# Two more ring tiles for weight chunks in the homes of the rotary tables, and base chunks loaded in order of use

### What does this kernel compute?

```python
def _binary_diff_weight(w, base):
    d = w - base
    coeff = jnp.mean(jnp.abs(d))
    return base + coeff * jnp.sign(d)
# attention: 32 query heads, 8 key/value heads, head width 16, rotary
# embedding on q and k, causal softmax, output projection Wo
x = _layernorm(x + attention(x))
gate, up = x @ W1.T, x @ W3.T          # W1, W3: 1792 x 512, both rebuilt
x = _layernorm(x + (silu(gate) * up) @ W2.T)   # W2 rebuilt
```

### Which lines change?

Two tiles `ring5` and `ring6` are laid over the rotary tables (`cs`, `sn`) and the rotary products (`ra0`, `rb0`), which are also the homes of the bases of chunks 12 and 13. They are each used once, for chunks 5 and 6; from chunk 7 on the five old tiles go around. The loads of bases 7 and 8 no longer stand behind a ring load, those of bases 12 and 13 wait for chunks 5 and 6 to be used, and those of 14, 15 and 16 move from ahead of the attention stages to places between ring loads 13 to 16.

```diff
--- before.py
+++ after.py
@@ -42,7 +42,7 @@
 MROWS = KROWS + 2
 NC = F // P // 2
 CW = 2 * D
-RING = 5
+RING, EARLY = 5, 7
 LAG = 2
 DIFFS_ON_VECTOR = (19, 20)
 WO_AFTER, X_AFTER = 13, 14
@@ -165,11 +165,18 @@
     Ot = at("Ot", [P, Q], F32, parts_at + 4096 + 3 * S * 2)
     ring_at = take(3 * CW * 4)
     ring = [at(f"ring{i}", [P, CW], F32, ring_at + i * CW * 4 if i < 3 else parts_at + 8192 + (i - 3) * CW * 4) for i in range(RING)]
+    ring += [at(f"ring{i}", [P, CW], F32, early + i * CW * 4) for i in range(RING, EARLY)]
     ra.append(at("ra1", [P, S], F32, late_at + 12288))
     rb.append(at("rb1", [P, S], F32, late_at + 14336))
 
     def base(c):
         return (base1, base3)[c // NC][:, c % NC] if c < 2 * NC else base2[:, c % NC]
+
+    def slot(c):
+        return c if c < EARLY else (c - EARLY) % RING
+
+    def uses(c):
+        return 1 if c < EARLY else (c - EARLY) // RING + 2
 
     def signs(c):
         return sg13[:, c] if c < 2 * NC else sg2[:, c % NC]
@@ -235,31 +242,40 @@
             def load_base(c):
                 sp.dma_start(base(c), bs[c]).then_inc(base_in[c], 16)
 
+            def chunk_used(c):
+                sp.wait_ge(sign_out, c + 1)
+                sp.wait_ge(*abs_made(c))
+
             def load_ring(c):
-                if c >= RING:
-                    sp.wait_ge(sign_out, c - RING + 1)
-                    sp.wait_ge(*abs_made(c - RING))
-                sp.dma_start(ring[c % RING][:], ws[c]).then_inc(w_in[c % RING], 16)
+                if c >= EARLY:
+                    chunk_used(c - EARLY if c < EARLY + RING else c - RING)
+                sp.dma_start(ring[slot(c)][:], ws[c]).then_inc(w_in[slot(c)], 16)
 
             for c in range(RING):
                 load_base(c)
                 load_ring(c)
             for c in range(RING, NC):
                 load_base(c)
-            for part, made in enumerate((hi_out, mid_out, lo_out)):
-                send_parts(sp, part, made)
-            for c in range(2 * NC, 2 * NC + 3):
-                load_base(c)
+            send_parts(sp, 0, hi_out)
+            send_parts(sp, 1, mid_out)
+            sp.wait_ge(roped, 4)
+            load_ring(RING)
+            send_parts(sp, 2, lo_out)
+            load_ring(RING + 1)
             sp.wait_ge(projected, 4)
-            for c in range(RING, 3 * NC):
+            load_base(NC)
+            load_base(NC + 1)
+            for c in range(EARLY, 3 * NC):
                 load_ring(c)
-                late = c + 2
-                if late in range(NC, 2 * NC):
-                    load_base(late)
+                late = c + 2 if c < 10 else c + 1
+                if late == 2 * NC - 2:
+                    chunk_used(RING)
+                if late == 2 * NC - 1:
+                    chunk_used(RING + 1)
                 if late == 2 * NC + 3:
                     sp.wait_ge(pick_copied, len(PICKS))
                     sp.wait_ge(q_in, 96)
-                if 2 * NC + 3 <= late < 3 * NC:
+                if late < 3 * NC and c != 10:
                     load_base(late)
                 if c == WO_AFTER:
                     sp.dma_start(woT[:], wo).then_inc(wo_in, 16)
@@ -278,9 +294,9 @@
             pool.memset(expo[:], -0.5).then_inc(filled, 1)
             pool.memset(mk1[:, 0:2 * P], 0.0).then_inc(filled, 1)
             def diff(c):
-                pool.wait_ge(w_in[c % RING], 16 * (c // RING + 1))
+                pool.wait_ge(w_in[slot(c)], 16 * uses(c))
                 pool.wait_ge(base_in[c], 16)
-                pool.tensor_tensor(ring[c % RING][:], ring[c % RING][:], base(c), ALU.subtract).then_inc(diff_out, 1)
+                pool.tensor_tensor(ring[slot(c)][:], ring[slot(c)][:], base(c), ALU.subtract).then_inc(diff_out, 1)
 
             def power(n):
...
```

More of the change, by code:

```diff
@@ L90, in layer @@
     on_turned, on_copied, out_done = sem("on_turned"), sem("on_copied"), sem("out_done")
-    w_in = [sem(f"w_in{i}") for i in range(RING)]
+    w_in = [sem(f"w_in{i}") for i in range(EARLY)]
     base_in = [sem(f"base_in{i}") for i in range(3 * NC)]
@@ L315, in sign_abs @@
                 act.wait_ge(diff_out, c + 1)
-                act.activation(signs(c), ring[c % RING][:], ACT.Sign).then_inc(sign_out, 1)
+                act.activation(signs(c), ring[slot(c)][:], ACT.Sign).then_inc(sign_out, 1)
                 if c not in ABS_ON_VECTOR:
                     act.wait_ge(sign_out, c + 1)
-                    act.activation(ring[c % RING][:], ring[c % RING][:], ACT.Abs,
+                    act.activation(ring[slot(c)][:], ring[slot(c)][:], ACT.Abs,
                                    accum_out=asum[:, c // NC, c % NC:c % NC + 1]).then_inc(abs_out[0], 1)
@@ L470, in abs_sum @@
                     dve.wait_ge(diff_out, c + 1)
-                    dve.tensor_reduce(asum[:, c // NC, c % NC:c % NC + 1], ring[c % RING][:], AX_X, ALU.add,
+                    dve.tensor_reduce(asum[:, c // NC, c % NC:c % NC + 1], ring[slot(c)][:], AX_X, ALU.add,
                                       apply_absolute_value=True).then_inc(abs_out[1], 1)
@@ L643, in diff @@
             def diff(c):
-                dve.wait_ge(w_in[c % RING], 16 * (c // RING + 1))
+                dve.wait_ge(w_in[slot(c)], 16 * uses(c))
                 dve.wait_ge(base_in[c], 16)
                 dve.wait_ge(diff_out, c)
-                dve.tensor_tensor(ring[c % RING][:], ring[c % RING][:], base(c), ALU.subtract).then_inc(diff_out, 1)
+                dve.tensor_tensor(ring[slot(c)][:], ring[slot(c)][:], base(c), ALU.subtract).then_inc(diff_out, 1)
             low(0)
```

### What does the profiler show before the change?

The page is one execution under the profiler, slowest core; times in us unless marked ns, Lnnn a source line. Parts: engine busy times, 40 slices in busy tenths (PEclk is TensorE's granted clock), DMA queues, the critical chain, the costliest instruction groups (busy, mean ns, idle before and its releaser), DMA issues.

```text
span 180.6 us, 3192 instructions; the slowest of 8 cores (177.9 to 180.6 us)
## 1 busy us (share of the span) xinstructions
PE 161.3 (89%) x1204; PEld 118.2 (65%) x1204; DVE 137.7 (76%) x292; ACT 110.5 (61%) x152; POOL 55.8 (31%) x35
## 2 busy tenths in 40 slices
PE   7896998998499989989899877999999999999960
PEld 7755885644235445445445356899999999888840
DVE  4066596687638889889737798969999999999262
ACT  1102046697987999999986696458659644454000
POOL 8200235991186855647665002000000000000011
PEclk9999999999958999999999999999999999999997
DMA  5999999999999888999992030000000000000003
GB/s 122 209 259 319 335 332 326 277 220 331 289 335 252 255 240 301 266 308 303 324 337 110 0 101 17 4 0 0 0 4 0 0 4 4 0 0 0 0 0 116
DMA packets 9999, 28.45 MB, mean 157 GB/s; under 512 B 1280, under 2 KB 3328, under 8 KB 9856
## 3 DMA queue, kind: packets, MB, share of 16 engines
q1 hardware_dynamic: 9264, 27.79, 50.9%
q10 hardware_dynamic: 720, 0.46, 1.2%
HBM read 26.94 MB, written 0.52 MB: 152 GB/s over the span
## 4 chain that ended last, share of the span: by engine, by line
PE 65%; ACT 13%; DMA 7%; DVE 6%; issue 5%; SPq 1%; POOL 1%; POOLq 0%; ACTq 0%; DVEq 0%
PE PS L941 11%; PE PS L942 11%; PE PS L943 11%; DMA wqT<-wq 7%; PE PS L737 6%; ACT sg L316 5%; ACT Pt L372 5%; PE PS L715 4%; PE PS L762 4%; PE PS L847 4%; PE PS L822 3%; PE PS L811 3%; PE PS L796 3%; PE PS L723 2%; PE PS L812 1%
## 5 line engine op out<-in xcount | busy, mean ns | idle before, releaser
L283 POOL TENSOR_TENSOR ring<-ring,base 128x1024 f32<-128x1024 f32 x19 | 44.6, 2355 | 30.0 <-DMA ring<-ws 23.6
L546 DVE CUSTOM_DVE_ANT_0 masked<-PS,mk 128x256 bf16<-128x256 f32 (+1 forms) x64 | 33.1, 547 | 11.4 <-PE PS L762 11.3
L941 PE MATMUL PS<-XH,WH 128*128 128x256 f32 x112 | 31.8, 284 | 0.4 <-DVE XL L660 0.4
L942 PE MATMUL PS<-XL,WH 128*128 128x256 f32 x112 | 31.7, 283 | 0.0
L943 PE MATMUL PS<-XH,WL 128*128 128x256 f32 x112 | 31.7, 283 | 0.0
L591 DVE SCALAR_TENSOR_TENSOR base<-sg,coef,base 128x1024 f32<-128x1024 int8 x21 | 27.7, 1328 | 0.0
L289 POOL TENSOR_TENSOR rstd<-var,expo 128x1 f32<-128x1 f32 x4 | 2.7, 667 | 76.7 <-DVE var L636 76.7
L622 DVE TENSOR_TENSOR WL<-base,WH 128x1024 fp32r<-128x1024 f32 x21 | 25.4, 1212 | 0.0
L423 ACT ACTIVATE WH<-base 128x1024 fp32r<-128x1024 f32 x21 | 21.9, 1053 | 4.9 <-DVE base L591 3.6
L372 ACT ACTIVATE Pt<-PS 128x768 f32<-128x768 f32 (+1 forms) x24 | 20.2, 879 | 3.0 <-PE PS L812 2.8
L941 PEld LDWEIGHTS PS<-XH,WH 128*128 128x128 f32 x112 | 21.5, 192 | 0.6 <-issue 0.6
(11 more groups left out here) (89 smaller groups left out, 260.4 us busy)
## 6 DMA issues: line engine op xcount, KB each, us to landing
base<-bs SPq DMA_DIRECT2D x21, 512.0 KB, 11.0
ring<-ws SPq DMA_DIRECT2D x21, 512.0 KB, 7.1
xT<-xt SPq DMA_DIRECT2D x2, 512.0 KB, 7.9
wqT<-wq SPq DMA_DIRECT2D x2, 512.0 KB, 13.7
woT<-wo SPq DMA_DIRECT2D x1, 1024.0 KB, 10.2
Qs<-parts SPq DMA_DIRECT2D x6, 128.0 KB, 8.1
y<-x SPq DMA_DIRECT2D x1, 512.0 KB, 8.3
out<-y SPq DMA_DIRECT2D x2, 256.0 KB, 2.1
```

What stands on the lines that cost most here:

```text
L283: pool.tensor_tensor(ring[c % RING][:], ring[c % RING][:], base(c), ALU.subtract).then_inc(diff_out, 1)
L546: least = dve.tensor_tensor_reduce(masked[:, n % 2, c], PS[:, n % 2, c], mk1[:, S - keys:S], -1.0, -MASKED, ALU.add, ALU.min, negM[:, g % ...
L941: pe.matmul(to, sH, mH, start=first, stop=False)
L942: pe.matmul(to, sH, mL, start=False, stop=False)
```

### How long did it take before?

| what | value |
|---|---|
| time, median of 3 runs | 181.79 us |
| profiled execution, its own time | 183.0 us |
| its span on the slowest core (core 4) | 180.6 us |
| spans of the 8 cores | 177.9 to 180.6 us |
| busy: TensorE / VectorE / ScalarE / GpSimd | 161.3 / 137.7 / 110.5 / 55.8 us |
| chain that ended last: TensorE / ScalarE / DMA / VectorE | 65% / 13% / 7% / 6% |
| granted clock of TensorE, mean on core 4 | 0.975 |
| moved by DMA | 28.45 MB |

### Faster or slower?

Change in run time: +0.48%.

The kernel after took 182.97 us in the median of 20 runs, the kernel before 181.78 us in its 20 runs beside it; the ratio is 1.0048, with a 95% interval of 1.0025 to 1.0071. A small but real loss. In some executions, of every kernel here, cores are granted a clock near 0.83 or one core comes late (three of the 20 of the kernel after, the highest 198.73 us, and most of those of the experiments), so the ratio leaves such executions out, and the experiments are read from the cores at 0.95 and above.

The account below looks back on a forecast made before the run. From about 36 to 105 us the chain of waits was taken to run through ScalarE and TensorE, not GpSimd. With 0 removed and 0 added on that path, it predicted 181.7 us, range 180.9 to 182.6.

Parts of the forecast that it names:

- The early tiles close GpSimd's gap of 7.47 us before chunk 5: Before chunk 5, GpSimd's subtraction starts near 41.5 instead of 48.93 us; its sign pass, about 10 us later, does not move.
- The head start of the early tiles is gone by chunk 12: Load queue: from chunk 12 on, a ring load waits for the same chunk as before, so the lead is gone.
- A base between the late ring loads delays what follows by 1.7 to 2.0 us: Late load queue: base 14 goes ahead of ring load 14; 512 KB at 257 to 300 GB/s, 1.7 to 2.0 us.
- The delay fits into the slack: Subtractions to sign passes: slack 4.3 us at chunk 14, about 10 us at chunk 17; both hold the delay, 0 added.
- The strongest way to a slower kernel: Late attention: base 14, projection weights and ring load 14 land late; chunk 14 misses its sign pass by 1.5 us; 183.3 us.
- Everything after 114 us stays: After attention, from 114 us to the end: the loads stay as they are, as do those before 24 us.

### Why was the prediction wrong?

It forecast 181.7 us and no change, with 0.57 on "within 0.3%" and 0.19 on slower by more; measured were 182.97 us against 181.78 us, a ratio of 1.0048.

**The main cause.** The change moved the base loads of chunks 14 to 16 from ahead of the attention stages into the queue behind ring load 13. There the queue is full, at 301 GB/s with a DMA share of 0.92, so that GpSimd's last subtraction, that of chunk 18, ended on average 4.53 us after the coefficient was taken (the mean absolute difference that the weights are rebuilt with), where it had ended after 1.55. By then VectorE rebuilds the first two weight chunks, ahead of the normalisations of the last two attention heads, which TensorE waits for; that of the last one is called the last head below. A rebuilding pass and a subtraction exclude each other: the two passes took 4.58 to 5.98 us instead of 2.55 to 4.58. From the coefficient to the first gate matmul the mean over the cores went from 17.50 to 18.51 us. With the same loads and the last two subtractions cut to one column each it was 17.60 us and the two passes took 2.48 us on every core; with the bases early again and the new tiles kept, 17.67 us over ten cores; with the bases moved late and no new tiles, 18.40 us over eight; with the two subtractions made to coincide with the two passes in the old kernel, 20.46 us. Over the full length of the kernel, against the kernel before on the same chip, the collision made by hand cost 2.96 us (± 0.44), the late bases alone 0.87 (± 0.63) on one chip and 0.41 (± 0.85) on another, and the cut subtractions 0.04 (± 0.35).

**Point by point.**
- *The early tiles close GpSimd's gap of 7.47 us before chunk 5 but shorten nothing, since ScalarE never waits for a subtraction.* Right as to the time. The gap shrank to 3.57 us instead of closing, because the load of chunk 5 still had to land; that subtraction started at 43.99 us, not near 41.5. Its sign pass came 8.8 us after the old end, not 10. The sign passes kept 0.0 us of idle time before them, and the time from the first query projection to the coefficient was 79.6 us before and 79.4 after.
- *The head start of the early tiles is gone by chunk 12.* Right, and more than that: with all tiles taken, the queue moved 98 GB/s for the 10 us from 57 us on, where the kernel before moved 258 GB/s.
- *A base between the late ring loads delays what follows by 1.7 to 2.0 us.* Too small. That priced one base of 512 KB. Three of them stand in a full queue ahead of chunks 17 and 18, while one other base, that of chunk 18 or 19, moved behind the ring load in question; the last of those subtractions ended 3.0 us later against the coefficient.
- *The delay fits into the slack, 4.3 us at the sign pass of chunk 14 and about 10 us at that of chunk 17, so nothing is added to the path.* This is the step that failed. The slack was measured to ScalarE's sign pass alone, the subtraction's consumer, and to that it held. GpSimd's neighbour on VectorE was left out, a term put at nothing without a reason. The trace of before shows it: the subtraction of chunk 18 ran at 95.69 to 98.05 us on the slowest core, the coefficient came at 96.52, and the two passes took 3.61 us there against 2.55 on a core where GpSimd ended earlier. That collision was there before and cost nothing, because TensorE reached the last head 6.93 us after the coefficient anyway. VectorE's own way there is the pair of passes plus 1.98 us (5.69 gives 7.67, 5.98 gives 7.96, and 6.79, with the collision put in by hand, 8.77), so it fits as long as the pair stays under 4.95 us and the third pass is not held as well: the longest pair of before, 4.58, was 0.37 us from the edge. With only the bases late, a held third pass of 2.94 us gave 7.57 us to the last head behind a pair of 3.93.
- *The strongest way to a slower kernel is chunk 14 missing its sign pass, 183.3 us.* That the price came near is chance; the mechanism did not happen: ScalarE waited for no subtraction.
- *Everything after 114 us stays.* Right: from the first gate matmul to the end it was 66.6 us before and 66.5 after.
- *TensorE's clock, which the forecast did not mention.* About half of the 1.01 us lies between the last head and the first gate matmul, 11.07 us after and 10.57 before. There TensorE, after longer waits, also had less clock: 0.71 granted in 104 to 108 us on the slowest core after, between the levels of 1.2 and 2.4 GHz, where the slowest core of before had 1.00; the first two matmuls of the last projection took 1.75 us instead of 1.14. With the two subtractions cut, most of it was gone: 10.67 us. Over all runs, counting cores at a clock of 0.95 or more, the 17 that reached the last head 7.5 us or more after the coefficient took 10.91 us or more from there. The tie is not strict: of the 31 that still took 6.93 us to the last head, five took 11.01 to 11.21 us behind it (one in the kernel after, two with the bases early again), and all five are among the ten that had come to the coefficient fastest, in 78.5 or 78.6 us from the first query projection. What sets the clock there stays open.

**What stays open.** The 1.01 us between coefficient and feed-forward come from one execution of each kernel, and that of the kernel after was a long one: the mean of its core spans, 179.4 us, is the highest of the 19 executions in which all its cores ran above 0.94 (178.7 in the mean). So the 1.01 us may be too much, and that they are close to the 0.87 us that the ratio of 1.0048 makes on 181.78 us may be partly chance. What the change cost is best taken from the ratio, and how it comes about from the experiments. The change also put bases 17 to 20 one ring load further back, and no run moved bases 14 to 16 without them. The new tiles with the old order of the bases may cost up to 0.17 us or nothing.

### What carries over to other kernels?

When a change makes an off-path engine later, measure its slack to two things: its consumer, and the next instruction of an engine that shares a resource with it; a collision that costs nothing today says how near the edge it is. More buffers early are worth little if they are used once: here the queue ran ahead, stood still, and then carried deferred bytes at its busiest time. Loads without a waiting condition should not stand behind loads that wait: issued ahead of the attention stages again, the bases brought the stretch from the coefficient to the first gate matmul back to 17.67 us from 18.51. Whether the 10 us in which the queue stood would have served as well was not run.

### What did the runs show of the hardware that was not expected?

- VectorE's two-input pass over 128 x 1024 took 1.27 us alone and 3.38 to 3.48 us beside a GpSimd subtraction of 2.35 us. The wait is inside the instruction's own duration: the trace shows no idle time before it, and VectorE only looks busier (139.6 us against 137.7). A group whose mean rises with an unchanged count is the sign to look for.
- GpSimd is held as well: the subtraction that met a rebuilding pass took 2.91 us on the slowest core of the kernel after and 3.27 us with only the bases late, against 2.36.
- With the collision put in by hand, VectorE got its turn between two back-to-back GpSimd subtractions, so that two passes and two subtractions alternated, 6.79 us for the pair on every core.
- Where TensorE's way to the last head grew by 0.51 us in the mean, the stretch behind it grew by 0.50 us, and the one core looked at there had a granted clock of 0.71 against 1.00; with GpSimd's last two subtractions cut, the stretch behind kept 0.10 us of that. Five of 31 cores had a longer stretch behind (11.01 to 11.21 us) without a longer way to the last head.
